# Backward B and C: raw projection on TensorE and a four-tap convolution on VectorE, in place of four tap matmuls

### Which function is being tuned?

```python
def _dconv(x, w, b):                       # depthwise, four taps, causal
    xt = x.transpose(0, 2, 1)
    out = jax.lax.conv_general_dilated(xt, w[:, None, :], (1,), [(D_CONV - 1, 0)], feature_group_count=CONV_DIM)
    return (out + b[:, None]).transpose(0, 2, 1)

def _mamba2(x, in_w, conv_w, conv_b, dt_bias, A_log, Dp, norm_w, out_w):
    zxbcdt = x @ in_w.T
    z = zxbcdt[..., :D_INNER]
    xBC = zxbcdt[..., D_INNER:D_INNER + CONV_DIM]
    ...
    xBC = jax.nn.silu(_dconv(xBC, conv_w, conv_b))
    xh = xBC[..., :D_INNER].reshape(Bsz, L, NHEADS, HEADDIM)
    Bm = xBC[..., D_INNER:D_INNER + D_STATE]
    Cm = xBC[..., D_INNER + D_STATE:]
    y = _ssd(dt, A, xh, Bm, Cm) + Dp[None, None, :, None] * xh
    ...
out_fwd = _mamba2(x, ...)
out_bwd = _mamba2(jnp.flip(x, 1), ...)
return out_fwd + jnp.flip(out_bwd, 1)
```

### What does the change do?

For the backward direction (d = 1) TensorE projects B and C once with the raw weights, over 131 columns for each sequence, and VectorE adds up the four taps into a new tile, cvb. ScalarE takes its SiLU from cvb in place of the bank, and does so after z and x of the unit and not first in the step. The PSUM bank is released by VectorE, and a new semaphore, bc_read, tells TensorE and VectorE that ScalarE has read cvb. The forward direction stays as it was. GpSimd multiplies the taps into the weights for the forward direction alone.

```diff
@@ -1433,9 +1434,12 @@
                         if u == 0:
                             pe.wait_ge(taps_ready, 1)
                         o = open1(pe, "bc", u)
-                        for tap in range(TAP):
-                            m = pe.matmul(o[:, 0:B * P], wtap[:, d, tap, :], x_src[d][:, :, c * P + tap:c * P + tap + P],
-                                          start=(tap == 0), stop=(tap == TAP - 1))
+                        if d:
+                            m = pe.matmul(o[:, 0:B * CW], bcw[:, d, :], x_src[d][:, :, c * P:c * P + CW], start=True, stop=True)
+                        else:
+                            for tap in range(TAP):
+                                m = pe.matmul(o[:, 0:B * P], wtap[:, d, tap, :], x_src[d][:, :, c * P + tap:c * P + tap + P],
+                                              start=(tap == 0), stop=(tap == TAP - 1))
                         filled1(m, "bc", u)
 
                     def z_job(u):
@@ -1468,7 +1472,10 @@
                     def bc_products(u):
 
                         k = u % 2
-                        done1(pe, "bc", u)
+                        if UNITS[u][0]:
+                            pe.wait_ge(bc_read, UNITS[u][1] + 1)
+                        else:
+                            done1(pe, "bc", u)
                         o = open1(pe, "bt", u)
                         filled1(pe.transpose(o[:, 0:P], BT[:, k, :], ident[:, :]), "bt", u)
                         o = [open1(pe, "G", u, b) for b in range(B)]
@@ -1638,14 +1645,20 @@
 
                     def bc(u):
                         d, k = UNITS[u][0], u % 2
-                        full1(act, "bc", u)
+                        if d:
+                            done1(act, "bc", u)
+                        else:
+                            full1(act, "bc", u)
                         if u >= 2:
                             full1(act, "y", u - 2, 1)
                         for b in range(B):
                             for t, r in ((BT, slice(0, MN)), (CT, slice(MN, 2 * MN))):
-                                m = act.activation(t[half[b], k, :], psum1("bc", u)[r, b * P:(b + 1) * P], ACT.Silu,
-                                                   bias=convb[r, d, 2:3])
-                        taken1(m, "bc", u)
+                                src = cvb[r, b, :] if d else psum1("bc", u)[r, b * P:(b + 1) * P]
+                                m = act.activation(t[half[b], k, :], src, ACT.Silu, bias=convb[r, d, 2:3])
+                        if d:
+                            m.then_inc(bc_read, 1)
+                        else:
+                            taken1(m, "bc", u)
 
                     def squares(u):
                         d, c = UNITS[u]
@@ -1722,7 +1735,7 @@
                         act.activation(gv[:, q % 2, 0:n, :], gv[:, q % 2, 0:n, :], ACT.Silu).then_inc(g_ready, 1)
 
                     def step(u):
-                        if u + 1 < NU:
+                        if u + 1 < NU and UNITS[u + 1][0] == 0:
                             bc(u + 1)
                         for q in fin_at(u):
                             unit_variance(q)
@@ -1731,6 +1744,8 @@
                         if u + 1 < NU:
                             z_silu(u + 1)
                             x_silu(u + 1)
+                            if UNITS[u + 1][0]:
+                                bc(u + 1)
                         for q in eh_at(u):
                             rows_copy(q)
                         if u:
@@ -1854,9 +1869,9 @@
                     pool.memset(zero4[:, :], 0.0)
                     pool.memset(eps_b[:, :], 1e-5).then_inc(eps_ready, 1)
                     pool.wait_ge(taps_loaded, 32)
-                    for d in range(2):
-                        m = pool.tensor_tensor(wtap[:, d, :, :], wtap[:, d, :, :],
-                                               bcw[:, d, :].unsqueeze(1).broadcast_to([P, TAP, P]), ALU.mult)
+                    d = 0
+                    m = pool.tensor_tensor(wtap[:, d, :, :], wtap[:, d, :, :],
+                                           bcw[:, d, :].unsqueeze(1).broadcast_to([P, TAP, P]), ALU.mult)
                     m.then_inc(taps_ready, 1)
                     pool.wait_ge(pos1_ready, 1)
                     for n in range(SCATTERS):
@@ -2016,6 +2031,22 @@
                                 else:
                                     taken1(m, "conv", u, i)
 
+                    def conv_bc(u):
+                        d, c = UNITS[u]
+                        full1(dve, "bc", u)
+                        if c:
+                            dve.wait_ge(bc_read, c)
+                        src = psum1("bc", u)[:, 0:B * CW].rearrange("p (b t) -> p b t", b=B)
+                        then(dve.tensor_scalar(cvb[:, :, :], src[:, :, 0:P], convw[:, d, 2, 0:1], 0.0, ALU.mult, ALU.add))
+                        for tap in range(1, TAP):
+                            m = dve.scalar_tensor_tensor(out=cvb[:, :, :], in0=src[:, :, tap:tap + P],
+                                                         scalar=convw[:, d, 2, tap:tap + 1], in1=cvb[:, :, :],
+                                                         op0=ALU.mult, op1=ALU.add)
+                            if tap < TAP - 1:
+                                then(m)
+                            else:
+                                taken1(m, "bc", u)
+
                     def scans(u):
                         k = u % 2
                         for b in range(B):
@@ -2129,6 +2160,8 @@
                     for u in range(NU):
                         if u + 1 < NU:
                             conv(u + 1)
+                            if UNITS[u + 1][0]:
+                                conv_bc(u + 1)
                         outputs(u)
                         if u + 1 < NU:
                             scans(u + 1)
```

More of the change, by code:

```diff
@@ L1299, in build @@
             xs = s1("xs", P, 2, 2, B, P)
+            cvb = s1("cvb", P, B, P)
             BT = s1("BT", P, 2, P)
@@ L1346, in build @@
                 "scattered1", "ve1_ready", "rstd1_ready", "v_ready", "g_ready", "dve_steps1"))
-            skip_ready, xb_ready = sem("skip_ready"), sem("xb_ready")
+            skip_ready, xb_ready, bc_read = sem("skip_ready"), sem("xb_ready"), sem("bc_read")
             root1_ready, yh_ready, scaled_ready = sem("root1_ready"), sem("yh_ready"), sem("scaled_ready")
```

### What does the profiler show before the change?

The page is one execution under the profiler, slowest core; times in us unless marked ns, Lnnn a source line. Parts: engine busy times, 40 slices in busy tenths (PEclk is TensorE's granted clock), DMA queues, the critical chain, the costliest instruction groups (busy, mean ns, idle before and its releaser), DMA issues. The chain is left out here.

```text
span 699.4 us, 15788 instructions
## 1 busy us (share of the span) xinstructions
PE 620.6 (89%) x6016; PEld 503.7 (72%) x6016; DVE 424.7 (61%) x1131; ACT 329.8 (47%) x794; POOL 275.8 (39%) x294
## 2 busy tenths in 40 slices
PE   4997999999999999999999998459499999999934
PEld 2546996489998469999549897347378778788824
DVE  5379850863331574441388855388548787789943
ACT  3563235644444754443764322244276696583500
POOL 3001387301110001111263742128737557757784
PEclk9999999999999999999999999668889999999976
DMA  7400321116664006661010100032130320100022
GB/s 260 132 1 2 117 105 48 55 43 184 202 191 142 1 7 204 201 200 54 15 50 13 32 21 2 28 108 82 36 88 16 93 76 13 47 16 14 12 56 55
DMA packets 40603, 52.84 MB, mean 76 GB/s; under 512 B 5584, under 2 KB 30160, under 8 KB 40528
## 3 DMA queue, kind: packets, MB, share of 16 engines
q1 hardware_dynamic: 37456, 45.53, 21.7%
q0 software_dynamic: 3072, 6.30, 2.9%
HBM read 41.26 MB, written 10.55 MB: 74 GB/s over the span
## 5 line engine op out<-in xcount | busy, mean ns | idle before, releaser
L967 POOL TENSOR_TENSOR og_g<-o_g,gate 128x512 f32<-128x512 f32 x32 | 41.1, 1284 | 258.1 <-DVE o_g L1128 145.2
L834 ACT ACTIVATE hT<-bank,we 128x128 f32<-128x128 f32 x156 | 45.1, 386 | 77.5 <-PE bank L709 77.5
L600 PE MATMUL bank<-xT,wqkv 128*128 128x512 f32 x128 | 62.7, 613 | 0.0
L1233 DVE TENSOR_SCALAR ebuf<-ebuf 128x512 f32<-128x512 f32 x64 | 28.5, 445 | 53.4 <-ACT ebuf L894 53.4
L1143 DVE TENSOR_TENSOR obuf<-bank,we 128x128 f32<-128x128 f32 x39 | 11.2, 287 | 72.3 <-PE bank L719 72.3
L1097 DVE TENSOR_TENSOR sm<-bank,causal 128x512 f32<-128x512 f32 x64 | 41.1, 683 | 17.5 <-PE bank L618 17.5
L894 ACT ACTIVATE ebuf<-bank 128x512 f32<-128x512 f32 x64 | 38.0, 598 | 26.1 <-PE bank L600 20.7
L926 POOL DMA_INDIRECT xn<-eo_sorted,posi x32 | 31.8, 995 | 31.1 <-DMA eo_sorted<-obuf 22.2
L719 PE MATMUL bank<-we,hT 128*128 128x128 f32 x312 | 43.3, 282 | 0.0
L709 PE MATMUL bank<-xTr_all,we 128*128 128x128 f32 x312 | 41.2, 275 | 0.0
L600 PEld LDWEIGHTS bank<-xT,wqkv 128*128 128x128 f32 x128 | 23.4, 194 | 23.3 <-issue 22.6
(11 more groups left out here) (286 smaller groups left out, 1547.5 us busy)
## 6 DMA issues: line engine op xcount, KB each, us to landing
we<-in_we SPq DMA_DIRECT2D x39, 578.0 KB, 3.9
w<-in_we SPq DMA_DIRECT2D x19, 258.0 KB, 3.2
xs_sorted<-zero_t SPq DMA_DIRECT2D x1, 2496.0 KB, 12.1
eo_sorted<-obuf SPq DMA_DIRECT2D x39, 64.0 KB, 3.7
xTr_all<-xs_sorted SPq DMA_DIRECT2D x9, 256.0 KB, 3.8
wqkv<-in_w_qkv SPq DMA_DIRECT2D x2, 768.0 KB, 7.5
x_all<-in_x SPq DMA_DIRECT2D x4, 256.0 KB, 3.8
xr<-xs_sorted SPq DMA_DIRECT2D x4, 256.0 KB, 2.8
```

The costliest lines, as they stand in the source:

```text
L600: filled0(pe.matmul(o[:, :], wqkv[:, c:c + P], xT[:, g, :], start=True, stop=True), "qk", g, j)
L834: m = act.activation(hT[:, t % 2, i, :], psum0("eh", t)[:, i * P:(i + 1) * P], ACT.Gelu, bias=bias[:, i:i + 1])
L967: pool.tensor_tensor(og_g[:, :, :], o_g[:, :, :], gate[:, :, p * P:(p + 1) * P], ALU.mult).then_inc(og_ready, 1)
```

### What were the times without the change?

| quantity | before |
|---|---|
| time, median of three runs | 700.98 us |
| profiled execution: its own time, its span | 701.24 us, 699.4 us |
| busy in the span: TensorE matmuls | 620.6 us (89%) |
| weight loads | 503.7 us (72%) |
| VectorE | 424.7 us (61%) |
| ScalarE | 329.8 us (47%) |
| GpSimd | 275.8 us (39%) |
| unit loop, 466 to 699 us of the span: TensorE, VectorE, ScalarE, GpSimd busy | 193.42, 171.78, 122.76, 157.50 us |
| tap matmuls L1437, backward | 64 instructions, median 377 ns, from 473.7 to 657.4 us |
| ScalarE BT L1646, idle before it for PE L1437 | 50.6 us in 11 waits |

### Did it help?

The kernel now needs 2.1% more time.

The changed kernel takes 715.88 us, median of four runs (714.37 to 719.48). The ratio to the kernel before is 1.0206, 95% interval 1.0172 to 1.024: about 14 us slower. It was slower than the forecast of 708 us and outside its range.

The account below looks back on a forecast made before the run. The prediction held that TensorE, though busy nearly all the time, does not set the loop's pace alone, waiting for ScalarE's xs. Terms +6, +1, +2.5 and -2.5 gave net +7: 708 us, range 702.5 to 714, 0.86 slower.

Parts of the forecast that it names:

- TensorE is not the bound: Second layer's loop: TensorE saves about 1.4 us in each of eight units, but in expert-set steps only waits longer for xs.
- ScalarE's activations leave a hidden wait: Steps 4, 6, 8 and 10: four activations, 1.45 us, move behind xs; about +1.5 us each, +6 us.
- VectorE's operations: Backward units: four added operations of 0.41 to 0.47 us with three dependences, about 2 us, ahead of the outputs.
- The start: At the start VectorE's extra 2 us delays first outputs and so the scatters, less TensorE's saving: +1 us.
- Near the end: Two backward units where VectorE is busy 14.35 of 15 us: +2.5; TensorE's saving around 615 to 645 us: -2.5.
- The credit of 2.5 us: TensorE's saving counts in about two steps around 615 to 645 us: -2.5 us.
- VectorE's charge: Near the end, two backward units where VectorE is busy 14.35 of 15 us: +2.5 us.

### Why was the prediction wrong in size and right in direction?

The forecast was 708 us, slower, with a range of 702.5 to 714 us. The kernel took 715.88 us against 701.62 us for the kernel before beside it. The main cause of the loss is that two chains grew at once, by about the same length. VectorE got four more operations, 2.0 us, in front of the outputs and the scans, and TensorE waits for the banks that these release. ScalarE's four activations for B and C, 1.6 us, left a wait of 8 us in which they were free, and now stand between xs and the gelus. With three of VectorE's four operations taken out the interval between backward units in the expert stage (the transposes of xs of unit 7 to those of unit 9) fell only from 27.64 to 27.40 us; with three of ScalarE's four activations taken out the interval just ahead of it (units 5 to 7, nearly all at full clock) stayed at 27.65 us; with both out it fell to 26.30 us (26.00 us before the change), and the whole kernel to 703.54 us. A part of the loss, some 3 us by the longer matmuls in the chain that ended last, goes with a lower clock of TensorE.

**TensorE is not the bound: right.** The prediction said that the 1.4 us saved in each backward unit would only lengthen a wait in the expert steps. The kernel before the change with one tap matmul in place of four for the backward units took 702.15 us, ratio 1.0008 (0.9992 to 1.0024), and its wait for xs grew from 0.50 to 0.85 us. The Trainium skill, page "Perfetto Trace Analysis", section "Identifying the Most-Contended Engine", takes the engine with the highest occupancy as the one to optimize first, and judges TensorE's headroom by its matmul work against the peak and by the share of its weight loads. Here weight loads are 72% of the span and matmuls 89%, more than any other engine's share, and relieving TensorE of 48 matmuls gained nothing that could be measured: the dependences between engines decided.

**ScalarE's activations leave a hidden wait: right, but not alone.** The prediction charged about 1.5 us in each of the four steps with first expert products, 6 us. The intervals between one backward unit and the next, read at the transposes of xs, grew by 1.42, 1.65, 1.64 and 3.08 us from unit 3 to unit 11, 7.8 us. (The loss of a step lies partly ahead of that reading and partly behind it; counted from unit 5 to 13 it would be 9.0 us, and the end's share smaller by 1.2.) That the sum is near 6 is partly luck. 1.5 us of the 7.8 are the clock, below; and in the first of the four intervals the charge was VectorE's, since taking out three of its operations alone brought it from 28.28 to 26.74 us (26.86 us before). That the position is what costs ScalarE's share is shown: with one tap on VectorE, moving the same four activations back to the front of the step brought the interval from 27.40 to 26.24 us and the kernel from 709.21 to 704.99 us. VectorE's one operation moved forward with them.

**VectorE's operations: right about the size, wrong about where they act.** The prediction had about 2 us, and the trace of one step shows the four operations from 562.91 to 564.94 us. But it counted them at the start and near the end alone. In the expert steps they were a second chain that held the step just as long. The prediction didn't follow the banks: TensorE's transposes of yg reuse the bank that B and C were projected into, and waited 5.4 us in four steps for VectorE to release it, where ScalarE had released it early before. The sum for these steps came out nearly right all the same, since parallel chains don't add.

**The start: +1 us predicted, -0.1 us measured.** The second backward unit's transposes came at 510.16 us, against 510.30 us. From the first unit's transposes to these the changed kernel took 40.51 us and the kernel before 40.49 us; with the raw projection issued four times, so that TensorE saves nothing, it was 40.97 us. So TensorE's shorter projection may have made up for VectorE there, on one execution of each.

**Near the end: +2.5 for VectorE less 2.5 for TensorE predicted, about +6 measured.** This is the step that failed. The intervals of units 11 to 13 and 13 to 15 grew by 2.59 and 1.50 us, the way from there to the last yg (GpSimd's work on the last unit's outputs) by 1.26 us, and what follows by 0.6 us. The way from the xs transposes of unit 11 to the last yg tells the terms apart, on one profiled execution of each kernel:

| kernel | unit 11 to the last yg, us |
|---|---|
| before the change | 64.94 |
| before, one tap matmul on TensorE | 64.71 |
| after the change | 70.29 |
| after, raw projection issued four times | 67.74 |
| after, one tap on VectorE | 66.62 |
| the same, ScalarE's activations first | 65.62 |

The credit of 2.5 us, which the prediction gave for TensorE's saving in about two steps around 615 to 645 us, was not there: TensorE's saving alone shortens this way by 0.2 us, in a kernel whose chain near the end is mostly GpSimd's. VectorE's charge was real but nearer to 1 us (67.74 to 66.62). ScalarE's activations, which the prediction charged in the expert steps alone, cost another 1 us here (66.62 to 65.62). And 2.6 us (70.29 to 67.74) went when TensorE's matmuls were put back and the clock stayed at 1.00. These differences are estimates, since chains that run side by side do not add exactly.

**The clock: not in the sum.** In the changed kernel the granted clock was 0.77 between 585 and 600 us and 0.89 in two later stretches, where it had been 1.00. In the first, 32 expert matmuls took 5.74 us, against 3.84 us before; in the second, 24 took 4.08 us, against 2.94 us. Both stand in the chain that ended last, so about 3 us of the loss are an estimate of the clock's part. The interval from unit 9 to 11 is 1.55 us longer than its neighbour at full clock (29.20 against 27.65 us), which is most of the 1.8 us by which this stage missed. The clock fell after TensorE had waited twice for VectorE, 0.69 and 1.32 us. The Trainium skill, page "TensorE: Matmul & The Clock Gate", section "A second HAM failure mode: psum-queue depth-cycling", tells of short idle times between groups of matmuls, as a kernel cycles through the banks, that let the clock swing between half and full. This trace agrees in kind. It is not the whole of it, since the same two waits stood one set of products earlier, at 562 to 565 us, and the clock stayed at 1.00. Between 525 and 660 us the clock fell in three of the eight kernels, and they are the three in which VectorE does all four operations and TensorE waits for them: the changed kernel, the one with three activations taken out, and the one with the raw projection issued four times. Relief of TensorE alone did not do it: the kernel before with one tap matmul stayed at 1.00, and so did the kernel with one tap on VectorE, with TensorE busy for 12.73 of 15 us from 585 to 600 us, where the changed kernel had 12.83. With the raw projection issued four times, so that TensorE's matmuls were as many as before, the clock was 0.93 and then 0.95, and the kernel took 714.3 us (712.64 to 715.54), which overlaps with the 714.37 to 719.48 us of the changed kernel. What exactly brings the clock down stays open.

### What carries over to other kernels?

An engine that is busy over 95% of a stretch (14.41 of 15 us from 570 to 585 us, before the change) can still be a follower: before work is moved off it, find in the timeline what ends its last short waits. Work that goes to another engine is paid by where it stands in that engine's order, so look for the long wait to put it in, and follow each buffer that it now holds to the next job that needs it. When two chains grow together, undo both before calling either one innocent: here shortening VectorE's chain alone brought 0.24 us of an interval and ScalarE's alone 0.00 us, and the pair 1.34 us.

### What did the runs show of the hardware?

- Four dependent VectorE operations on 128x256 values out of PSUM start 0.51 us apart (the four of the backward B and C take 2.03 us from the first start to the last end), while six operations of the convolution of x, in two interleaved chains, take 2.44 us, 0.41 us each. A single chain paid 0.1 us more for each operation.
- The same 32 expert matmuls took 3.84 us at full clock, 5.74 us at a lower clock in the changed kernel after its new waits for VectorE, and 5.76 us in the kernel with three of ScalarE's activations taken out.
- Runs of the changed kernel with a lower mean granted clock took longer: 714.37 and 714.76 us at 0.940, 716.99 us at 0.938, 719.48 us at 0.928. The kernel before spread about as far, from 699.3 to 703.95 us in 19 runs, at mean granted clocks of 0.956 and 0.945.
